# A decoder block with routed experts: two normalisations on GpSimd, an output weight centred once, routing slots as running counts

**Trace summary.** One profiled execution on the slowest core, in us unless ns is written; L12 is line 12 of the kernel. 1 busy time (PEld: TensorE's weight loads), 2 busy tenths in 40 slices (PEclk: granted clock), 3 DMA queues, 4 the chain that ended last, 5 costly groups with the idle time before them and its releaser, 6 DMA issues.

```text
span 1257.8 us, 28612 instructions
## 1 busy us (share of the span) xinstructions
PE 1160.7 (92%) x9880; PEld 980.6 (78%) x9880; DVE 951.2 (76%) x2200; ACT 714.5 (57%) x1134; POOL 734.5 (58%) x818
## 2 busy tenths in 40 slices
PE   6999999999999999999999999999998899999910
PEld 4888888888888888888888888888875588887810
DVE  3768787878778787878787877878786277776747
ACT  4666666666666666666666666666653133333316
POOL 5344475647464565647474646556566277777756
PEclk8999999999999999999999999999998899999965
DMA  7560210101010000101010101000001223332348
GB/s 250 215 182 26 74 42 13 42 15 35 17 31 25 23 29 18 38 10 44 17 35 13 35 17 31 25 23 21 5 22 37 64 88 102 91 90 79 95 139 278
DMA packets 62187, 76.62 MB, mean 61 GB/s; under 512 B 8538, under 2 KB 44387, under 8 KB 62144
## 3 DMA queue, kind: packets, MB, share of 16 engines
q1 hardware_dynamic: 52928, 59.06, 15.3%
q0 software_dynamic: 9216, 17.01, 4.1%
HBM read 35.73 MB, written 42.39 MB: 62 GB/s over the span
## 4 chain that ended last, share of the span: by engine, by line
PE 69%; DVE 13%; issue 8%; POOL 5%; DMA 3%; ACT 2%; DVEq 0%; POOLq 0%; ACTq 0%; SPq 0%
PE ps_work L1323 9%; PE ps_turned L1207 8%; PE ps_values L1309 8%; PE ps_scores L1295 6%; PE ps_values L1211 4%; PE ps_work L1211 3%; POOL result_rows L624 3%; PE ps_values L1213 3%; PE ps_values L1212 3%; PE ps_scores L1552 3%; PE ps_work L1213 3%; PE ps_work L1212 3%; PE ps_turned L1211 2%; PE ps_scores L1290 2%; PE ps_turned L1212 2%
## 5 line engine op out<-in xcount | busy, mean ns | idle before, releaser
L528 POOL TENSOR_TENSOR P<-P,rec 128x968 f32<-128x968 f32 x128 | 230.9, 1804 | 172.8 <-DVE rec L958 171.8
L946 DVE TENSOR_REDUCE top<-ps_scores 128x8 f32<-128x968 f32 x128 | 147.7, 1154 | 77.0 <-PE ps_scores L1295 73.7
L624 POOL DMA_INDIRECT result_rows<-kT,qT x160 | 157.3, 983 | 74.8 <-issue 47.6
L700 ACT ACTIVATE P<-shifted,rn 128x968 f32<-128x968 f32 x128 | 140.8, 1100 | 84.8 <-DVE shifted L949 84.5
L534 POOL DMA_INDIRECT routed_rows<-routed,slot x120 | 124.5, 1038 | 88.7 <-DVE slot L1005 55.3
L956 DVE TENSOR_REDUCE total<-P 128x8 f32<-128x968 f32 x128 | 147.9, 1156 | 28.9 <-ACT P L700 25.4
L949 DVE TENSOR_TENSOR shifted<-ps_scores,top 128x968 f32<-128x968 f32 x128 | 149.3, 1166 | 5.5
L1309 PE MATMUL ps_values<-PT,V 121*64 121x128 f32 x2048 | 143.4, 280 | 5.0 <-ACT PT L652 4.7
L1207 PE MATMUL ps_turned<-ident,P 128*121 128x128 f32 x1024 | 143.8, 283 | 1.9 <-POOL P L528 1.8
L652 ACT ACTIVATE PT<-ps_turned 121x1024 f32<-121x1024 f32 x128 | 130.3, 1018 | 19.8 <-PE ps_turned L1207 16.3
L1207 PEld LDWEIGHTS ps_turned<-ident,P 128*121 128x121 f32 x1024 | 121.6, 183 | 22.5 <-issue 18.3
(11 more groups left out here) (235 smaller groups left out, 2425.4 us busy)
## 6 DMA issues: line engine op xcount, KB each, us to landing
routed_rows<-unused SPq DMA_DIRECT2D x20, 524.0 KB, 6.6
qT<-routed_rows SPq DMA_DIRECT2D x40, 262.0 KB, 2.7
qT<-result_rows SPq DMA_DIRECT2D x16, 512.0 KB, 4.6
xT<-in_xT_dram SPq DMA_DIRECT2D x16, 256.0 KB, 2.6
x_raw<-in_x_dram SPq DMA_DIRECT2D x16, 256.0 KB, 2.7
result_rows<-zeros SPq DMA_DIRECT2D x8, 512.0 KB, 6.7
result_rows<-x SPq DMA_DIRECT2D x16, 256.0 KB, 2.3
out_dram<-P SPq DMA_DIRECT2D x16, 256.0 KB, 3.7
```

The source lines that it names most:

```text
L528: pool.tensor_tensor(part, part, rec[half][:].unsqueeze(2).broadcast_to([T, HH, KEYS]), ALU.mult).then_inc(s["probs_normed"], 1)
L624: pool.indirect_dma_start(out=ys_d, out_offset=bass.IndirectOffsetOnAxis(ap=xg[u % RING][:, r, D:D + 1].bitcast(I32), axis=0), in_=yg[u % ...
L700: nc.scalar.activation(P[k % 2][:, HH * half:HH * (half + 1), :].rearrange("p h j -> p (h j)"), shifted[half][:].rearrange("p b h j -> p ( ...
L946: chain.link(v.tensor_reduce(top[:], scores, AX_X, ALU.max))
```

**Timings so far.**

| what | value |
|---|---|
| time, median of 3 runs | 1259.18 us (1256.08 to 1260.95) |
| the profiled execution: its own time, its span | 1259.79 us, 1257.8 us |
| mean granted TensorE clock | 0.969 of full speed |
| TensorE busy | 1160.7 us (92%) |
| VectorE busy | 951.2 us (76%) |
| ScalarE busy | 714.5 us (57%) |
| GpSimd busy | 734.5 us (58%) |
| VectorE reduction over 968 values per partition | 1.154 us in the mean |

**Task.**

```python
x = _layernorm(x + self_attention(x, Wq, Wk, Wv))             # x1
# cross-attention: layer_norm(x1, g_norm) -> q; context -> k, v; one null key and value
out = softmax(q @ k.T) @ v                                    # 16 heads
x = _layernorm(x + layer_norm(out @ Wout, g_out))             # x2
# experts
logits = x @ Wg.T
top_v, top_i = top_k(logits, 2); gates = softmax(top_v)
cap = int(N * K * 1.25 / E)                                   # 2560 slots each
pos = cumsum(one_hot(top_i)) - 1; keep = pos < cap
out = sum over kept (token, expert): gate * ((gelu(xe @ W1a) * (xe @ W1b)) @ W2)
x = _layernorm(x + out)

def layer_norm(t, g, eps=1e-05):
    mean = jnp.mean(t, axis=-1, keepdims=True)
    var = jnp.mean((t - mean) ** 2, axis=-1, keepdims=True)
    return (t - mean) * jax.lax.rsqrt(var + eps) * g
```

**Modification.** GpSimd runs `self_apply` and, but for the last group, `out_apply`, directly behind its own roots. The output weight has its mean over the output features taken off once, at the start; the product with it is then centred, and its variance comes from a sum of squares on ScalarE (`square_out`) in place of `bn_stats` and `bn_aggr` on VectorE. The running count of each expert starts at the expert's first slot, so that positions are slots, and what lies past the expert's limit is moved out of bounds before the one-hot product. The row numbers are kept in the routed rows themselves. The constant products ahead of the first tile are 62, where they were 58, and six more follow the turning of its rows.

```diff
+            chain.link(pool.tensor_scalar(taken[:], rev[:], -float(CAP), float(X * CAP), ALU.mult, ALU.add))
+            chain.link(pool.tensor_scalar(limit[:], rev[:], -float(CAP), float((X + 1) * CAP), ALU.mult, ALU.add))
...
+            def self_apply(g):            # GpSimd
+                pool.wait_ge(s["x1_rstd"], g + 1)
...
+                for b in range(GB):
+                    last = pool.tensor_scalar(x1[:, b, :], r1[:, b, :], mv1[:, b, 0:1], rs1[:, b:b + 1],
+                                              ALU.subtract, ALU.mult)
+                last.then_inc(s["x1_done"], 1)
...
+            def out_apply(g):             # GpSimd
...
+                for b in range(GB):
+                    last = pool.tensor_scalar(x2[:, b, :], r2[:, b, :], mv2[:, b, 0:1], rs2[:, b:b + 1],
+                                              ALU.subtract, ALU.mult)
+                last.then_inc(s["x2_done"], 1)
...
                     if k == 3 and more(g):
                         self_rstd(g + 1)
+                        self_apply(g + 1)
                         pool.wait_ge(s["v_done"], GB * g + GB)
                         split_ctx(g + 1)
                     if q:
                         pool.wait_ge(s["out_var"], GB * g + (k - 1))
-                        rsqrt(rs_o[:], mv_o[:, 1:2], lne_o[:]).then_inc(s["out_rstd"], 1)
+                        rsqrt(rs_o[:], sq_o[:], lne_o[:], 1.0 / D).then_inc(s["out_rstd"], 1)
...
                     if k == 1 and routes(g):
                         pool.wait_ge(s["r2_var"], g)
                         rsqrt(rs2[:], mv2[:, :, 1], lne2[:]).then_inc(s["x2_rstd"], 1)
+                        out_apply(g)
...
+            def square_out(n):            # ScalarE
+                act.wait_ge(s["out_scaled"], n)
+                wait(act, s["out_rstd"], n - 1)
+                nc.scalar.activation(squares[:], ps_w[:, W, 0:D], ACT.Square, accum_out=sq_o[:]).then_inc(s["out_var"], 1)
...
+                    if q:
+                        square_out(GB * g + (k - 1))
                     if p:
                         keep_OT(cnt, 0)
...
             keep_PT(last_half, 0)
+            square_out(B - 1)
             keep_OT(last_half, 0)
...
+                if of is early_three:
+                    square_out(B)
                 act.wait_ge(s["x2T_done"], count)
...
+            def centre_wout():            # VectorE
+                dve.wait_ge(s["wout_in"], 16)
+                chain.link(v.tensor_reduce(wmean[:], wout_sb[:], AX_X, ALU.add))
+                chain.link(v.tensor_scalar(wmean[:], wmean[:], -1.0 / D, None, ALU.mult))
+                v.tensor_tensor(wout_sb[:], wout_sb[:], wmean[:].unsqueeze(2).broadcast_to([128, H * E // 128, D]),
+                                ALU.add).then_inc(s["wout_set"], 1)
...
-            def out_stats(g, k):
-                dve.wait_ge(s["wout_done"], GB * g + (k - 1))
-                chain.link(v.bn_stats(st_o[:], ps_w[:, W, 0:D]))
-                alone(dve)
-                v.bn_aggr(mv_o[:], st_o[:]).then_inc(s["out_var"], 1)
-                dve.wait_ge(s["out_var"], GB * g + (k - 1))
-                v.scalar_tensor_tensor(centred[:], ps_w[:, W, 0:D], mv_o[:, 0:1], g_out_bc[:], ALU.subtract,
-                                       ALU.mult).then_inc(s["out_centred"], 1)
+            def out_scale(g, k):
+                dve.wait_ge(s["wout_done"], GB * g + (k - 1))
+                v.tensor_tensor(scaled[:], ps_w[:, W, 0:D], g_out_bc[:], ALU.mult).then_inc(s["out_scaled"], 1)
...
                     if c:
                         shift(c, cnt, 0, p)
-                    if k == 2 and routes(g):
-                        out_apply(g)
+                    if k == 0 and isinstance(g, int) and g == 0:
+                        centre_wout()
                     if q:
-                        out_stats(g, k)
-                    if k == 3 and more(g):
-                        dve.wait_ge(s["x1_saved"], g + 1)
-                        self_apply(g + 1)
+                        out_scale(g, k)
...
                 # route_slots
+                chain.link(v.tensor_tensor(over[:, of], pos[:, of], limit[:].unsqueeze(1).broadcast_to([T, n, X]), ALU.is_ge))
+                v.reciprocal(rows[:, 0, of, D + 1], gate[:, of])
+                chain.link(v.scalar_tensor_tensor(pos[:, of], over[:, of], float(SKIP), pos[:, of], ALU.mult, ALU.add))
+                v.tensor_tensor(rows[:, 1, of, D + 1], ex[:, of], rows[:, 0, of, D + 1], ALU.mult)
                 chain.link(v.tensor_tensor(at[:, :, of], oh[:, :, of], pos[:, of].unsqueeze(1).broadcast_to([T, 2, n, X]), ALU.mult))
+                v.tensor_scalar(rows[:, :, of, D].bitcast(I32), routed[:, :, of, D].bitcast(I32), float(K2 * GB), None, ALU.add)
                 chain.link(v.tensor_reduce(place[:, :, of], at[:, :, of], AX_X, ALU.add))
+                v.tensor_scalar(places_to[:, :, of], place[:, :, of], 1.0, None, ALU.mult).then_inc(s["slots_done"], 1)
...
-            spin(58)
+            spin(62)
...
             turn_rows(0, 0)
+            spin(6)
             expert_pair(0)
```

More of the change, by code:

```diff
@@ L172, in decoder @@
         OT = sb("OT", [128, 8, T])
-        st_o, mv_o, rs_o, lne_o = sb("st_o", [T, 6]), sb("mv_o", [T, 2]), sb("rs_o", [T, 1]), sb("lne_o", [T, 1])
-        centred = sb("centred", [T, D])
+        st_o, sq_o, rs_o, lne_o = sb("st_o", [T, 6]), sb("sq_o", [T, 1]), sb("rs_o", [T, 1]), sb("lne_o", [T, 1])
+        squares, wmean = sb("squares", [T, D]), sb("wmean", [128, H * E // 128])
+        scaled = sb("scaled", [T, D])
         r2, mv2, rs2, lne2 = sb("r2", [T, GB, D]), sb("mv2", [T, GB, 2]), sb("rs2", [T, GB]), sb("lne2", [T, GB])
@@ L186, in decoder @@
         picked = sb("picked", [T, GB, X], BF16)
[L187 to L191, removed]
+        dlt, ex, gate = sb("dlt", [T, GB]), sb("ex", [T, GB]), sb("gate", [T, GB])
+        pos, taken, limit = sb("pos", [T, GB, X]), sb("taken", [T, X]), sb("limit", [T, X])
+        at, over = sb("at", [T, 2, GB, X]), sb("over", [T, GB, X])
+        place = sb("place", [T, 2, GB])
         slot, slot_last = sb("slot", [T, 2, GB], I32), sb("slot_last", [T, 2, GB], I32)
-        result_row = sb("result_row", [T, 2, GB])
         s = {}
@@ L201, in decoder @@
                        sA_done sV_done sS_done sPT_done sPV_done x1T_done x2T_done logits_done rank_done
-                       shifted_done totals_done out_centred out_var r2_done
+                       shifted_done totals_done out_scaled out_var wout_set r2_done
                        sS_masked r1_done r1_var x1_done x2_done picked_done rank_read slots_done dlt_done r2_var
@@ L479, in _ @@
             chain.link(pool.memset(zeros[:], 0.0))
-            chain.link(pool.memset(unused[:], 0.0))
-            pool.memset(taken[:], 0.0).then_inc(s["zero_set"], 1)
+            pool.memset(unused[:], 0.0).then_inc(s["zero_set"], 1)
             split_ctx(0)
@@ L492, in _, with rsqrt @@
                 chain.link(pool.memset(routed[:, j, :, D + 2], float(1 - j)))
+            chain.link(pool.tensor_scalar(taken[:], rev[:], -float(CAP), float(X * CAP), ALU.mult, ALU.add))
+            chain.link(pool.tensor_scalar(limit[:], rev[:], -float(CAP), float((X + 1) * CAP), ALU.mult, ALU.add))
             pool.memset(top[:], 0.0).then_inc(s["consts"], 1)
-            def rsqrt(dst, var, plus):
+            def rsqrt(dst, var, plus, of=1.0):
                 alone(pool)
-                chain.link(pool.tensor_scalar(plus, var, EPS, None, ALU.add))
+                chain.link(pool.tensor_scalar(plus, var, of, EPS, ALU.mult, ALU.add))
                 return pool.tensor_tensor(dst, plus, neg_half[:, 0:dst.shape[1]], ALU.pow)
@@ L512, in self_scale @@
                 rsqrt(rn1[:, 1, :], lnt[:, 2, :], lnt[:, 0, :]).then_inc(s["x1_norm"], 1)
+            def self_apply(g):
+                pool.wait_ge(s["x1_rstd"], g + 1)
+                wait(pool, s["x1_saved"], g)
+                wait(pool, s["x1T_done"], g)
+                wait(pool, s["r2_done"], GB * (g - 1) + 1)
+                alone(pool)
+                for b in range(GB):
+                    last = pool.tensor_scalar(x1[:, b, :], r1[:, b, :], mv1[:, b, 0:1], rs1[:, b:b + 1],
+                                              ALU.subtract, ALU.mult)
+                last.then_inc(s["x1_done"], 1)
             self_rstd(0)
+            self_apply(0)
             self_scale(0)
@@ L529, in norm_probs @@
                                    ALU.mult).then_inc(s["probs_normed"], 1)
+            def out_apply(g):
+                pool.wait_ge(s["x2_rstd"], g)
+                if not isinstance(g, int) or g >= 2:
+                    pool.wait_ge(s["rows_laid"], g - 1)
+                    pool.wait_ge(s["x2_saved"], g * 16 - 16)
+                    pool.wait_ge(s["x2T_done"], g - 1)
+                alone(pool)
+                for b in range(GB):
+                    last = pool.tensor_scalar(x2[:, b, :], r2[:, b, :], mv2[:, b, 0:1], rs2[:, b:b + 1],
```

(60 more changed lines are left out.)

**Outcome.** Slower: a run takes 4.4% more time than it did.

| what | before | after |
|---|---|---|
| time, median of 4 runs each | 1259.09 us | 1312.89 us (1312.35 to 1318.98) |
| ratio to before | | 1.0443, 95% interval 1.0422 to 1.0465 |
| the profiled execution: its own time, its span | 1259.79 us, 1257.8 us | 1312.38 us, 1310.6 us |
| VectorE busy | 951.2 us | 908.8 us |
| GpSimd busy | 734.5 us | 824.7 us |

What follows compares the result with a forecast made beforehand. TensorE was taken to bound the loop over the groups. Loop 0, start of the experts minus 2.6 us, final routing minus 0.3, start plus 0.7: minus 2.2 us, giving 1257.0 us, range 1250.5 to 1262.0.

Steps and rivals of the forecast that it cites:

- TensorE bounds the loop, so VectorE's savings are worth nothing: Loop over sixteen groups: TensorE busy 695.4 of 700 us, so VectorE's savings are worth at most 4.6 us, expected 0.
- Four passes on GpSimd take 1.2 us and fit into 2.4 us of slack at x2: Loop, x2 ahead of the softmax product: four passes over 128 values, some 1.2 us, fit 2.4 us of slack; 0.
- The squares on ScalarE fall between copies and cost nothing: Loop: the squares on ScalarE fall between copies that wait for TensorE; 0 for the loop.
- The constant products hold the clock: Start of the experts: four more constant products before the first rows and six behind fill TensorE's gaps; minus 2.6 us.
- The final routing and the start: Final routing: shorter slot arithmetic, longer path to each root, minus 0.3 us; start: centring and first x1 cost 0.7 us.
- The other side: Loop: passes twice the estimate, softmax products late at two places, TensorE waits 0.6 us fifteen times; 1266 us, chance 0.15.

**Why the prediction was wrong.**

I forecast 1257.0 us (1250.5 to 1262.0), with the loop over the groups unchanged and 2.6 us gained at the start of the experts. The kernel took 1312.89 us against 1259.09. The main cause is the normalisation of x1 and x2 on GpSimd: with both put back on VectorE the kernel took 1273.07 us. The loss lies in the loop: 3.65 us in each group of four sequences, from 58.15 to 61.80 us, some 55 us over fifteen. It has two causes: one that I named and priced too low, and one that I did not see.

**TensorE bounds the loop, so VectorE's savings are worth nothing: right as a bound, and short of the truth.** TensorE had been busy 695.4 of 700 us, and nothing came back from VectorE's shorter work. That the shorter work could cost time was not in the argument.

**Four passes on GpSimd take 1.2 us and fit into 2.4 us of slack at x2: wrong, the step that failed first.** I took 1.9 ns a value from GpSimd's product of two tensors over 968 values and carried it to a subtract-and-scale with two scalars per partition. A pass took 0.79 us over 128 columns, and 0.575 us in the run that halved the columns: 3.3 ns a column and 0.36 us fixed, so four took 3.13 us. The slack was read rightly: 3.13 us and the 0.33 us that GpSimd idled ahead of them, less 2.4, leave 1.06 us, and TensorE waited 1.04. The passes stand in GpSimd's order ahead of things that TensorE needs: at x2 ahead of the softmax product, at x1 ahead of its own input (0.64 us) and of the split of the context (0.61 us). I had called x2 the tightest place and worked out no slack at x1, which cost as much: with x1 alone back on VectorE the kernel took 1292.0 us, with x2 alone 1291.2, with both 1273.1. So the passes on GpSimd are the main cause, 40 of the 54 us.

**The squares on ScalarE fall between copies and cost nothing: wrong in the sum, for another reason than ScalarE's time.** With both normalisations back on VectorE, 15 us were left. The path from the output to the root of its variance was as long as before, 1.73 against 1.70 us. But VectorE, spared the variance, had the reciprocals of its softmax sums ready 0.7 us earlier, ahead of the root. GpSimd, which makes the root and then multiplies by the reciprocal sums, went straight on; VectorE's residual (the output times its root, added to its input), waiting for the same root, came 0.1 us later and lasted until the product had ended, 1.84 us instead of 0.31. TensorE then waited 0.76 us for the shifted scores of each group. Two useless VectorE operations ahead of the sums brought 1273.1 us down to 1256.3; taking the variance on VectorE again brought 1256.0. With the passes on GpSimd the residual is held just the same, as the root itself comes late there, so the two causes overlap: with x2 alone back on VectorE, the wait for the shifted scores only fell from 1.0 to 0.8 us. How the loss divides goes by the order in which the causes are taken out; the squares alone, with the passes left on GpSimd, were not taken back in any run.

**The constant products hold the clock: right.** TensorE's idle ahead of the first tile fell to 0.66 and 0.21 us, the granted clock from 1041 to 1044 us was full (1.00, where the same work had run at 0.50, the lower of the two levels), and the twelve products took 2.81 us instead of 5.26, the 2.45 us that I had counted on.

**The final routing and the start: not run alone, and the start priced too low.** In the one profile of each kernel, the last softmax product and the first turning of routed rows start 38.7 us apart before and 38.2 after, where I had the routing at 0.3 us less. The first softmax product started at 38.9 us before and at 42.0 after: the start lost 3.1 us where I had 0.7, and TensorE waited 5.03 us for the first x1 against 2.86. With both causes out, the rest of the change gained 2.3 us (ratio 0.9977, 0.9966 to 0.9987). That this is near the 2.2 us of my forecast does not bear out its sum, whose start had the first x1 on GpSimd.

**The other side.** I had named nearly the right event, passes at twice my estimate and the softmax products late at two places of each group, and priced it at 0.6 us a group, 1266 us, with a chance of 0.15 for slower. One product was late; the other place was x1 itself and the split of the context. The passes were at 2.6 times the estimate, and the two places cost 2.6 us a group (61.80 to 59.21 with both back on VectorE).

**What to carry to other kernels.**

Price a GpSimd instruction by a row of the same form: a cost per value from a long two-tensor product did not carry over to a short operation with two scalars per partition, and four short ones pay their fixed part four times. Before adding to an engine that is only 58% busy, list what stands behind the insertion in that engine's order and who waits for it; busy share is not slack. And before shortening work on an engine that is off the path, ask which two operations change places: if the residual and the product must not meet, order them by a dependence, not by luck (no run here did so).

**What the runs showed of the hardware.**

VectorE's residual, an operation with two operands in SBUF, was held to the end of a GpSimd product when it started during one: 1.74 us (552.88 to 554.62, the product ending at 554.47) and 1.84 us (531.47 to 533.31, the product ending at 533.16), against 0.31 to 0.35 us where it started first. The scaling, one of whose operands lies in PSUM, was not: it took 0.29 us from 536.95 us on, during a product of 535.49 to 537.32. Nor was the reciprocal, with one operand: 0.20 us from 550.95 us on, during a product of 549.95 to 551.76. The Trainium skill, SBUF — State Buffer, section "Who interferes with whom", says that a VectorE instruction with two SBUF inputs contends with a GpSimd instruction that reads SBUF, and that the order of issue decides which of the two blocks. The traces agree for VectorE coming second, with 1.74 and 1.84 us; where VectorE came first by 0.13 us, the product behind it lengthened from 1.80 to 1.88 us.

A held residual did not always cost time. In the kernel before, one of another step was held as well (1.25 us from 538.75 us on, behind a product that started at 538.05), and from 100 to 930 us TensorE waited 0.6 us in all for shifted scores.

Useless work on an engine off the path made the kernel 16.8 us faster (1273.07 to 1256.26 us).
